# Convolution and Fourier layer on eight cores: order of the corner loads, warm-up products, last-row terms and one output sum

### What does this kernel compute?

```python
# x: (16, 32, 96, 96) float32
x = x + dyn_conv(gn(x))        # gn: every channel normalised over its 96x96 image
x = x + fourier(gn(x))

def dyn_conv(x):               # kernels mixed for each sample by a gate over 7 experts
    gate = softmax(x.mean(axis=(-2, -1)) @ gate_w.T + gate_b)
    kw1 = einsum('be,eoihw->boihw', gate, experts_w1) + conv1_w    # kw2, kb1, kb2 likewise
    return x + conv3x3(relu(conv3x3(x, kw1, kb1)), kw2, kb2)

def fourier(x):                # 33 x 33 modes: frequencies 0..16 and -16..-1 in both directions
    X = einsum('bcnm,in,jm->bcij', x, Px_f, Pt_f)
    out = einsum('bcij,coij->boij', X, weights_real + 1j * weights_imag)
    return real(einsum('boij,in,jm->bonm', out, Px_i, Pt_i))
```

### What was edited?

The first group of corner loads is four loads instead of nine, and the other loads are moved later, four of the fourteen between or right behind the copies of image 0. Of TensorE's 24 first unread products, 20 run at once, and 5 more after the third part of image 0 has landed. Two unread products are added before image 1's transposes, and the seven before the way back become three. The last-row terms of the first two output slots are started before the selection is waited for, and ScalarE copies the last row ahead of selection steps 2 and 3. One of the sums of output and image, of slot 6, moves from ScalarE and GpSimd to VectorE.

```diff
@@ -260,7 +260,7 @@
               [(xn_vector, 1), (xn_vector, 2), (xn_scalar, 4), (xn_pool, 1), (xn_pool, 2), (xn_pool, 3)]]
 
         LE = (0, 4, 8, 12, 15, K1)
-        FINAL_POOL = tuple(S * k for k in range(3, ZCH - 1))
+        FINAL_POOL = tuple(S * k for k in range(3, ZCH - 2))
         OUT = ((0, 2), (2, 4), (4, 5), (5, 6), (6, 7), (7, ZCH))
 
         def store_out(eng, a, b):
@@ -335,26 +335,24 @@
             load_consts(1)
             load_weights(1)
             load_x(1)
-            load_corners(0, 8)
-            load_corners(8, 9)
+            load_corners(0, 4)
             load_tables()
             copy_ob(0, 0)
             copy_ob(1, 0)
-            load_corners(9, 10)
+            load_corners(4, 5)
             copy_ob(2, 0)
+            load_corners(5, 6)
             copy_ob(3, 0)
-            load_corners(10, 11)
+            load_corners(6, 8)
             copy_ga(0)
             copy_ga(1)
-            load_corners(11, 13)
-            load_corners(13, 14)
+            load_corners(8, 12)
             copy_ob(0, 1)
             copy_ob(1, 1)
+            load_corners(12, 13)
             copy_ob(2, 1)
             copy_ob(3, 1)
-            load_corners(14, 16)
-            load_corners(16, 17)
-            load_corners(17, 18)
+            load_corners(13, 18)
             store_x2(0)
             store_x2(1)
             reload_x2(1)
@@ -456,7 +454,6 @@
             final_add(0)
             final_add(1)
             final_add(2)
-            final_add(3)
         @block.scalar
         def _(act):
             def normalise(s, n):
@@ -652,9 +649,9 @@
             u_out(1, U_PARTS[2:4])
             d_start(0)
             d_start(1)
+            last_row()
             d_start(2)
             d_start(3)
-            last_row()
             d_start(4)
             z_copy(0)
             z_copy(1)
@@ -667,7 +664,6 @@
             z_copy(6)
             final_copy(5)
             z_copy(7)
-            final_copy(6)
         @block.vector
         def _(dve):
             count = {"step": 0}
@@ -993,6 +989,7 @@
             final(3, 1)
             final(4, 1)
             final(5, 1)
+            final(6, 0)
             final(6, 1)
             final(7, 0)
             final(7, 1)
@@ -1181,30 +1178,35 @@
                                                    corn[:, v, K1 - 1, C * l:C * l + C], start=(v == 0), stop=(v == 1))
                 ins.then_inc(last_ps_done, 1)
 
+            BACK_TILES = [(o, q, l) for o in range(2) for q in range(2) for l in range(2)]
+
+            def back_product(m, o, q, l, waves, rhs, **edge):
+                at = 64 * q + LP * l
+                return nc.tensor.matmul(zr_ps[m % 3][at:at + LP, S * W * o:S * W * (o + 1)], waves[:, 4 * m + 2 * o + q], rhs[:, l], **edge)
+
+            def last_back(k):
+                if k == 0:
+                    pe.wait_ge(back_ld, 16)
+                    pe.wait_ge(last_scalar, 1)
+                    pe.wait_ge(last_vector, 1)
+                else:
+                    pe.wait_ge(z_done, k - 1)
+                for o, q, l in BACK_TILES:
+                    for m in (k, k + 1):
+                        at = slice(LP * (m - k), LP * (m - k) + QB)
+                        last_one = back_product(m, o, q, l, last[at], last_t[at], start=((m > k or k == 0) and o == 0), stop=(m == k and k > 0 and o == 1))
+                        ins = last_one if m == k else ins
+                return ins
+
             def rows_back(k):
                 if k == 0:
-                    pe.wait_ge(back_ld, 16)
                     pe.wait_ge(d_selected, len(LE) - 1)
-                    pe.wait_ge(last_scalar, 1)
-                    pe.wait_ge(last_vector, 1)
                 if k >= 3:
                     pe.wait_ge(z_done, k - 2)
-                tiles = [(o, q, l) for o in range(2) for q in range(2) for l in range(2)]
-
-                def product(m, o, q, l, waves, rhs, **edge):
-                    at = 64 * q + LP * l
-                    return nc.tensor.matmul(zr_ps[m % 3][at:at + LP, S * W * o:S * W * (o + 1)], waves[:, 4 * m + 2 * o + q], rhs[:, l], **edge)
-
-                for o, q, l in tiles:
-                    ins = product(k, o, q, l, dsel, first_t, start=(k % 2 == 0 and o == 0), stop=(k % 2 == 1 and o == 1))
-                if k % 2 == 0:
-                    if k > 0:
-                        pe.wait_ge(z_done, k - 1)
-                    for o, q, l in tiles:
-                        for m in (k, k + 1):
-                            at = slice(LP * (m - k), LP * (m - k) + QB)
-                            last_one = product(m, o, q, l, last[at], last_t[at], start=(m > k and o == 0), stop=(m == k and o == 1))
-                            ins = last_one if m == k else ins
+                for o, q, l in BACK_TILES:
+                    ins = back_product(k, o, q, l, dsel, first_t, start=(k > 0 and k % 2 == 0 and o == 0), stop=((k == 0 or k % 2 == 1) and o == 1))
+                if k > 0 and k % 2 == 0:
+                    ins = last_back(k)
                 ins.then_inc(i1_ps, 1)
 
             def columns_back(k):
@@ -1223,7 +1225,9 @@
                                      start=True, stop=True).then_inc(i2_ps, 1)
 
             pe.wait_ge(warm_ready, 1)
-            warm_early(24, bank[4])
+            warm_early(20, bank[4])
+            pe.wait_ge(x_ld[0][XCH - 1], 16)
+            warm_early(5, bank[4])
             pe.wait_ge(const_ld[0], 16)
             pe.wait_ge(zeroed, CLEARED)
             stats(0)
@@ -1299,6 +1303,7 @@
             columns(0, 0, 1)
             columns(1, 0, 1)
             columns(2, 0, 1)
+            warm(2, bank[1])
             transposes(0, 1)
             transposes(1, 1)
             transposes(2, 1)
@@ -1331,7 +1336,8 @@
             bank_products(3, 1)
             bank_products(4, 0)
             bank_products(4, 1)
-            warm(7, zr_ps[2])
+            warm(3, zr_ps[2])
+            last_back(0)
             rows_back(0)
             rows_back(1)
             rows_back(2)
```

### Where does the old version spend its time?

The page is one execution under the profiler, slowest core; times in us unless marked ns, Lnnn a source line. Parts: engine busy times, 40 slices in busy tenths (PEclk is TensorE's granted clock), DMA queues, the critical chain, the costliest instruction groups (busy, mean ns, idle before and its releaser), DMA issues.

```text
span 131.5 us, 3723 instructions; the slowest of 8 cores (124.5 to 131.5 us)
## 1 busy us (share of the span) xinstructions
PE 112.2 (85%) x1537; PEld 65.3 (50%) x1537; DVE 73.3 (56%) x193; ACT 65.8 (50%) x113; POOL 32.0 (24%) x46
## 2 busy tenths in 40 slices
PE   6999996999039999999999997999876976999930
PEld 2335642455015455556555556899666943644400
DVE  3374799978102758850343777985785562082240
ACT  4004994857204993378992712763872051413510
POOL 6001043355300070056454431610000000003440
PEclk9999999999855599999999999689999999999998
DMA  3999999999998068986645899945793000006656
GB/s 90 214 272 278 342 309 321 332 311 280 218 226 209 29 155 195 204 201 185 167 94 101 230 341 263 246 103 142 223 249 119 5 5 0 5 0 184 190 169 180
DMA packets 18081, 24.28 MB, mean 185 GB/s; under 512 B 7568, under 2 KB 14224, under 8 KB 18064
## 3 DMA queue, kind: packets, MB, share of 16 engines
q1 hardware_dynamic: 18064, 24.04, 68.6%
HBM read 15.76 MB, written 4.72 MB: 156 GB/s over the span
## 4 chain that ended last, share of the span: by engine, by line
PE 41%; DVE 14%; DMA 12%; ACT 12%; issue 10%; POOL 6%; SPq 1%; DVEq 1%; ACTq 0%; POOLq 0%
PE bank L1022 11%; PE bank L1196 7%; DMA o_room<-o_room 7%; PE bank L1166 5%; DMA xin<-in_x 5%; PE bank L1222 4%; POOL xin L399 4%; PE bank L1100 3%; ACT o_room L510 2%; ACT o_room L508 2%; ACT u L557 2%; POOL o_room L390 2%; ACT norm L527 2%; DVE xin L804 2%; PE bank L1011 2%
## 5 line engine op out<-in xcount | busy, mean ns | idle before, releaser
L1022 PE MATMUL bank<-o_room,kern 128*64 128x480 f16 (+1 forms) x90 | 21.9, 394 | 5.2 <-DMA o_room<-o_room 5.2
L1023 PE MATMUL bank<-o_room,kern 128*64 128x480 f16 (+1 forms) x90 | 21.9, 395 | 0.0
L1022 PE MATMUL bank<-g_room,kern 128*64 128x480 f16 x90 | 19.8, 368 | 1.3 <-DVE kern L795 1.1
L1023 PE MATMUL bank<-g_room,kern 128*64 128x480 f16 (+1 forms) x90 | 19.1, 360 | 0.0
L390 POOL TENSOR_TENSOR o_room<-o_room 128x480 f16<-128x480 f32 (+3 forms) x16 | 12.1, 758 | 20.1 <-ACT o_room L510 19.4
L1022 PEld LDWEIGHTS bank<-o_room,kern 128*64 128x64 f16 x90 | 9.8, 117 | 14.0 <-issue 8.8
L1022 PEld LDWEIGHTS bank<-g_room,kern 128*64 128x64 f16 x90 | 9.3, 109 | 9.2 <-DVE kern L795 1.6
L431 POOL TENSOR_TENSOR o_room<-t_hl,o_room 96x384 f32<-96x384 f32 x4 | 4.0, 993 | 35.3 <-ACT t_hl L587 35.3
L1011 PE MATMUL bank<-t_hl 96*128 96x512 f16 x36 | 11.4, 488 | 1.2 <-DVE t_hl L895 1.2
L508 ACT ACTIVATE o_room<-bank,kb,wsc 128x480 f32<-128x480 f32 (+2 forms) x12 | 8.0, 681 | 8.8 <-PE bank L1023 8.7
L892 DVE TENSOR_TENSOR o_room<-bank,o_room 96x384 f32<-96x384 f32 x12 | 6.2, 549 | 10.7 <-PE bank L1222 10.7
(11 more groups left out here) (128 smaller groups left out, 193.2 us busy)
## 6 DMA issues: line engine op xcount, KB each, us to landing
corn<-in_corners SPq DMA_DIRECT2D x16, 544.0 KB, 10.6
xin<-in_x SPq DMA_DIRECT2D x6, 384.0 KB, 8.1
x_scratch<-xin SPq DMA_DIRECT2D x8, 288.0 KB, 6.9
o_room<-x_scratch SPq DMA_DIRECT2D x16, 144.0 KB, 3.1
g_room<-g_room SPq DMA_DIRECT2D x4, 294.0 KB, 4.4
out<-o_room SPq DMA_DIRECT2D x2, 576.0 KB, 4.1
out<-o_room SPq DMA_DIRECT2D x4, 288.0 KB, 3.2
o_room<-o_room SPq DMA_DIRECT2D x8, 122.5 KB, 4.8
```

The lines of the kernel that those rows point to most:

```text
L1022: nc.tensor.matmul(ps[0:64, 0:ng[0] * W], left[:, wp, d, :], lo[:, gp, a:a + ng[0], d:d + W], **edge)
L1023: ins = nc.tensor.matmul(ps[64:128, 0:ng[1] * W], right[:, wp, d, :], hi[:, gp, a:a + ng[1], d:d + W], **edge)
```

### How long did it take before?

| what | value |
|---|---|
| time, median of 3 runs | 135.13 us (135.0 to 136.03) |
| time of the profiled execution | 133.25 us |
| its span, slowest core (core 6) | 131.5 us |
| spans of cores 0 to 7 | 131.3, 124.6, 130.1, 130.2, 130.3, 124.5, 131.5, 129.4 us |
| mean granted TensorE clock of core 6, core 5 | 0.946, 0.959 |
| busy, core 6: PE, DVE, ACT, POOL | 112.2, 73.3, 65.8, 32.0 us |
| corner loads issued first (9 of 18) | from 7.11 to 13.32 us, 544 KB each |
| tables issued; time to landing | from 13.37 us; 20.5 and 21.0 us |
| DMA rate of core 6 in the slices from 6.6 to 32.9 us | 272 to 342 GB/s |
| shifted copies `o_room<-o_room` (122.5 KB), `g_room<-g_room` (image 1): median to landing | 4.8, 4.4 us |
| chain that ended last | PE 41%, DVE 14%, DMA 12%, ACT 12% |

### What was expected?

Bound: the transfer of image 0's last shifted copy, in a full queue behind nine corner loads. Terms: 5 + 2.5 (clock) + 1.5 (way back) + 0.3 (last sum) - 0.4 (warm-up) = 8.9 us, giving 126.2 us, range 122.8 to 129.8.

### Did it help?

The edit saved 2.8% of the run time.

The changed kernel takes 130.81 us (median of 4 runs, 129.54 to 131.65) where the kernel before takes 135.06 us (median of 4). The ratio is 0.972, with a 95% interval of 0.967 to 0.978: faster, by 3.7 us going by the ratio, where 8.9 us were forecast, and the time lies above the stated range of 122.8 to 129.8 us. The profiled execution took 130.73 us. Its cores span 123.3, 125.1, 124.8, 129.0, 126.4, 126.9, 126.5 and 128.8 us; the slowest is core 3.

A forecast was written before the change was run, and what follows sets the result against it.

The forecast's parts named there:

- First copy lands early: Image 0's second convolution: its last shifted copy lands in 3 to 5 us instead of 9.25, gaining about 5 us.
- The later corner loads have slack: Corner loads moved later: claimed to end long before 96 us; no cost for them in the sum.
- the collision: Corner loads collide with image 1's copies; the case for the range's high end, 129.8 us.
- a rival with a chance of 0.02: Slower, 136.6 us, chance 0.02: corner loads delay image 1's shifted copies, TensorE idles, clock drops, whole gain lost plus 1.5 us.
- The clock term: After image 0's first-copy wait, 38 to 47 us: a shorter wait brings full clock, 2 to 3 us more (2.5 summed).
- The way back: Near the end: earlier selection gains 0.9 us, last-row products hidden before it up to 0.8; 1.5 us summed.
- the last sum: Output sum moved to VectorE: worth 0.3 us at the last stores.
- The unread products: Warm-up edits: about neutral, charged 0.4 us for two more products.
- the low end of its range: 122.8 us: the case where the later clock drop, 0.83 over 80 to 90 us, goes too.

### Why was the prediction wrong?

**The main cause.** The change made the kernel 3.7 us faster (ratio 0.972), not 8.9, because the loads of the Fourier weights (the corner loads, 544 KB each) that it took away from in front of image 0's first shifted copy now stand in front of the later shifted copies, for which TensorE waits. With the twelve middle loads left out altogether, every engine's work unchanged (the products read the rows of the loads that are left), the kernel took 125.7 and 126.4 us in the two runs that can be compared, where the kernel before took 133.5 to 135.1 on the same chip: a ratio of 0.937. By the ratios, what these loads cost in the changed kernel is some 4.7 us of the 5.2 that are missing. The forecast of 126.2 us is close to the time of a kernel without these loads, but in the total only: the terms behind it were too large or too small one by one, as follows.

**First copy lands early: right, and smaller than forecast.** The prediction took 5 us from the wait for image 0's first shifted copy. On the slowest core that copy's transfer fell from 9.25 to 5.04 us and the convolution behind it starts 3.9 us earlier. On all eight cores it now starts at 33.0 to 34.3 us; before it was 36.1 to 39.3.

**"The later corner loads have slack": the step that failed.** The loads themselves have slack; the copies behind them have none. The prediction asked when the corner data was needed and put nothing into its sum for what stood behind these loads in the queue. It did name the collision, for the high end of its range and, with the whole gain lost, as a rival with a chance of 0.02; what came was a part of it. On the slowest cores the shifted copies of image 1's normalised image (the g copies) landed in 4.4 us at the median before and in 7.9 us (up to 8.5) after; without the four loads ahead of them they landed in 3.6 to 5.6 us. On the slowest core TensorE waited five times for copies, 7.2 us in all, instead of once for 5.2 us, and behind the last wait (2.19 us, up to 68 us) the granted clock fell: 0.79 over 66 to 74 us. The latest core summed image 1's second-norm statistics at 80.45 us, 0.35 us earlier than before. The new order alone was worth 2.2 us (ratio 0.983), against 7.5 in the sum. That the place in the queue counts, and not only the bytes, is seen with four of the later loads behind the g copies and ten behind all copies: the same bytes, and the g copies landed in 3.5 to 5.9 us.

The Trainium skill, "DMA: Bandwidth & Descriptors", section "Queues, rings and completion order", says that on each DMA engine the descriptors of one issuing queue are consumed in the order of its ring. By that a copy pays for the bytes issued ahead of it that have not moved yet, whoever needs them later; the trace agrees (8.5 us to landing behind the loads, 3.6 to 5.6 without them).

**The clock term: mechanism right, size wrong.** The forecast gave 2 to 3 us for full speed behind the wait. Full speed did return: 1.00 over 38 to 47 us. With the wait of the kernel before filled by 22 more unread products, and no transfer touched, the clock was full too, the stretch from image 0's second convolution to image 1's first took 11.2 to 11.5 us on all eight cores, where the six cores that waited long had taken 14.0 to 14.8, and the kernel gained 0.9 us (ratio 0.993, 0.989 to 0.997). A stage that is 3 us shorter was not 3 us off the end. Where the other 2 us went was not settled.

**The way back: right, a little small.** The forecast had 1.5 us for an earlier selection and last-row products that hide before it, and 0.3 for the last sum. From the end of the products with the corners (107.57 us before, 107.29 after) to the end of the span the slowest core takes 23.9 us before and 21.7 after, so 2.2 us. The selection ends 1.5 us behind these products instead of 2.6.

**The unread products: probably the wrong sign.** The forecast charged 0.4 us for the two added ahead of image 1's transposes. The trace has them fill a part of a wait (0.64 us down to 0.20 for the normalised image), and the clock stays full behind them: over 80 to 88 us it was 0.79 or 0.80 on six of eight cores of the kernel before, and 1.00 on all eight after. The 24 transposes take 3.3 us at full clock and 4.5 to 4.9 on those six cores. The forecast had this drop go at the low end of its range; it went, and the time still came out above the range. With everything but the new order the kernel gained 2.4 us (ratio 0.982), against 1.4 in the sum (the way back, the last sum and the unread products). The interval of that ratio, 0.974 to 0.989, reaches down to 1.4 us, and the two products were never timed alone, so their own share is not shown. The gains of the two halves of the change, 2.2 and 2.4 us, add up to more than the 3.7 of the whole; their intervals allow that.

**Moving is not removing.** With four of the later loads moved behind the g copies and ten behind all copies, the waits for copies fell to 1.2 to 3.7 us, and the statistics of the second norm were summed at 73 to 77 us, but the four runs took 130.4 to 133.5 us, and only that of 130.4 us can be compared. In the profiled execution, of 133.24 us, the traffic ran on beside the later products; TensorE stood idle for 1.51, 1.86 and 2.67 us at a time, and the clock was 0.66 and 0.53 in stretches behind the first and the last of these, on the slowest core. Which of TensorE's needs that traffic delays is not settled; the profile calls the idle time issue. The three idle times fall at the places in TensorE's program where the other kernels stop too, mostly for less (see the last section). The Trainium skill, "DMA: Bandwidth & Descriptors", section "Queues, rings and completion order", has every queue row of a core, the runtime's own refill row among them, served in turn by the same DMA engines. That instructions came late for this reason would fit, and no run here shows it.

### What carries over to other kernels?

When a load is moved back in a shared queue, list every transfer that now stands behind it and when its reader wants it; the deadline of the load itself says little. A stage that is freed must be followed to the next wait on each core: here one wait of 5.2 us became five that sum to 7.2. Where a kernel's bound is the traffic of one queue, leave the suspect loads out once and time it: that shows about what any order of them could win before orders are tried.

### What was not expected of the hardware?

- Two unread products, 0.6 us together, put where TensorE had waited for 0.64 us ahead of 24 transposes, went with another clock behind them. In the three kernels without them the transposes took 4.5 to 4.9 us on ten of 24 cores (six of eight in the kernel before, two with the new order alone, two with the long wait filled) and 3.3 to 3.5 us on the others; in the five kernels with them it was 3.3 to 3.5 us on all 40 cores. Later than the transposes the clock can drop all the same: over 80 to 88 us it is 0.73 to 0.88 on five cores of the kernel with the loads behind the copies, and 0.79 on one core of the kernel without twelve loads. No run has these two products as its only change.
- TensorE stands idle with nothing to wait for in the middle of the 68 last-row products, on 60 of the 64 cores profiled (1.41 us on core 6 of before, 1.63 on core 3 after, between 0.20 and 2.99 elsewhere), and not at all on four, cores 0 and 5 of before among them. The place is fixed in TensorE's program: it comes after 52 recorded products in the two kernels with the unread products of before, after 49 in the five that have three more unread products ahead of it, and after 30 in the one that has 22 more. A second stop, of 0.2 to 2.67 us on most cores, comes 126 recorded products behind the first in all of them (16 + 110, 19 + 107, 38 + 88); a third lies ahead of both, in image 1's products by columns, and lasts 1.5 to 2.1 us on five cores of the kernel with the loads behind the copies and 0.4 us or less elsewhere. So the stops go with the number of instructions ahead of it and not with the data. That TensorE's instructions come late there would fit, and was not tested. The corner loads alone do not set the length: the longest stop, 2.99 us, is on core 2 of the kernel without twelve of them.
